# Cross-attention on one core: a head's text output and its sum from one product, normalised in rows of queries by PE transposes, and a new order on every engine

## The chip, the cores and the metric

The kernel runs on one NeuronCore of one Trainium2 chip. The metric is the device time of one execution in microseconds (us). The engines are TensorE (PE), VectorE (DVE), ScalarE (ACT), GpSimd (POOL) and SyncE (SP, which issues all the DMAs here).

## What is computed

Eight batches of 256 queries of width 320 (20 heads of 16) attend to 112 text tokens and, in a second softmax with a mask from boxes, to 8 image tokens. The two results are added, projected, and the input is added. In FP32:

```python
q = _split_heads(hidden_states @ w_q, HEADS)
k = _split_heads(text @ w_k, HEADS)
v = _split_heads(text @ w_v, HEADS)
out_text = _merge_heads(_sdpa(q, k, v))
k_ip = _split_heads(ip_h @ w_k_ip, HEADS)
v_ip = _split_heads(ip_h @ w_v_ip, HEADS)
out_ip = _merge_heads(_sdpa(q, k_ip, v_ip, mask=mask_ip))
out = out_text + IP_SCALE * out_ip
out = out @ w_out + b_out
out = out + residual
```

## The kernel before

Precision is kept with FP32R operands that are split into a high part (ACT's copy) and a low part (a subtraction on DVE or POOL), and two or three products each. The constant work comes first: weights and context are split, all keys go to DRAM, all text values stay in SBUF, the image values go through DRAM and come back repeated over the heads. Then `every_step` runs step b = 0 to 7 on each engine; each engine has its own list in program order, and semaphores join them. Step b works on four batches at once:

- for batch c = b + 1: `score_a(c, n)`, ten times (n = 0 to 9), makes scores with queries in the partitions in one of two PSUM banks (L484), and DVE's `read_a` takes the row maxima (L998) and the image scores (L1001) out. A bank may be written again when the read before last is done (`a_used`). `transpose_max` (L493) turns the maxima, ACT and DVE split them (`high_shift`, `low_shift`), and SP writes them as extra rows below the queries (`shifts`, L312). POOL, ACT and DVE make the image softmax (`image_shift`, `image_exp`, `image_sum`, `image_norm`).
- for batch b: `score_b(b, p)`, ten pairs of heads, with keys in the partitions and the maxima subtracted by the extra rows (L507); ACT takes the exponential into `probs` (L788). `text_out` (L548) multiplies values and probabilities with the heads' dimensions in the partitions, four heads side by side; `text_sums` (L562) multiplies the same probabilities with ones, so that the sum stands in each of a head's rows. ACT makes a first inverse of the sum by a logarithm and an exponential (`seed`, L827, L829), DVE refines it and multiplies (`normalise`, L1035, L1037, L1043). `transpose_ip` (L520) turns the image probabilities, which ACT and DVE split into `pip` (L796, L798, L926), `image_out` multiplies them with the image values, ACT copies the result (`image_part`), POOL adds it to the text output (`output`, L1202), ACT takes the high part (L814), POOL and DVE the low part (L1151, L1060).
- for batch b - 1: `project_out` in two halves of queries, 16 products of 320 columns (in `three`, L415, as are all the FP32R products of three terms); DVE adds the residual (L1069), SP stores.
- for batch b + 2: `project_q`, 24 products of 256 columns (L415), ACT's `high_q` (L757, L759) and DVE's `low_q` (L926), and SP stores the queries to DRAM and loads them again in the layout of the score products.

SP's list matters before step 1: the store of batch 2's queries (L297), the loads of keys and queries of batch 2 (L287, L305), which wait for that store, and only then the shift rows of batch 1 (L312), on which `score_b(1, 0)` waits. Ahead of the store stand the writes of the keys (L356) and the broadcast of the image values of batches 1 to 7 (L394).

## Time and profile before

| | |
|---|---|
| median of 2 runs | 234.5 us (234.38 to 234.62) |
| profiled execution, its own time | 233.09 us |
| its span, first to last instruction | 230.9 us |
| busy: PE, PE weight load, DVE, ACT, POOL | 193.2, 155.9, 165.4, 126.8, 90.4 us |
| share of the chain that ended last: PE, DVE, DMA, SP's queue | 43%, 22%, 13%, 13% |
| mean granted clock of TensorE | 0.927 |

Busy is the time in which at least one instruction of the engine runs. PE's matmuls are pipelined, so one product's duration is longer than its distance to the next. The chain that ended last is followed back from the last instruction, at each step to what released it. "Granted clock" is TensorE's clock as a share of 2.4 GHz.

### The profile page before, as it was taken

The page shows a single profiled execution, that of the slowest core. Times are in us where ns is not written, and L with a number is a line of the kernel's source. Part 1 is how long each engine was busy: PE and PEld are TensorE (multiplying, and loading weights), DVE is VectorE, ACT ScalarE, POOL GpSimd, SP SyncE. Part 2 cuts the span into 40 slices and gives each one's busy share as a digit, 9 for nine tenths or more (in the row PEclk, how much of TensorE's full clock was granted, in tenths as well). Part 3 has the DMA queues.
Part 4 walks back from the last instruction along what each step waited for, and adds up shares of the span by engine and source line. Part 5 has one row for each costly group of instructions (what it writes and reads, how often), then busy time and mean ns, then how long its engine had stood idle before and what let it go on. Part 6 is the DMA issues. An engine that isn't in the chain of part 4 may idle for free.

```text
span 230.9 us, 4616 instructions
## 1 busy us (share of the span) xinstructions
PE 193.2 (84%) x1608; PEld 155.9 (68%) x1608; DVE 165.4 (72%) x375; ACT 126.8 (55%) x289; POOL 90.4 (39%) x99
## 2 busy tenths in 40 slices
PE   0799999599689830999998998999999869988963
PEld 0699999598676430866957767676696747765741
DVE  0779787145756506697898899889789797479592
ACT  3652672202368205693795597389377574539740
POOL 6011050000452067264844675365482456047300
PEclk9999999979799996599999999999999995699995
DMA  6999245969578746757566657547636742010211
GB/s 215 391 303 322 84 162 146 231 165 274 119 247 200 202 134 171 223 131 167 161 203 150 170 164 210 141 135 230 172 102 192 172 151 57 0 42 25 72 44 57
DMA packets 35254, 37.73 MB, mean 163 GB/s; under 512 B 11168, under 2 KB 32416, under 8 KB 35104
## 3 DMA queue, kind: packets, MB, share of 16 engines
q1 hardware_dynamic: 35232, 37.44, 57.0%
q8 instruction: 13, 0.21, 0.4%
q14 instruction: 9, 0.07, 0.1%
HBM read 25.63 MB, written 11.47 MB: 161 GB/s over the span
## 4 chain that ended last, share of the span: by engine, by line
PE 43%; DVE 22%; DMA 13%; SPq 13%; issue 4%; ACT 3%; POOL 1%; DVEq 0%; POOLq 0%
PE bank L415 22%; DVE negmax L998 10%; DMA q_dram<-q_l 7%; PE bank L548 6%; SPq L287 5%; PE bank L562 5%; PE bank L484 4%; PE bank L507 4%; SPq L305 3%; DVE late L1037 2%; DMA k_dram<-kc_more 2%; DVE q_l L926 2%; DVE ips L1001 2%; SPq L356 2%; DVE pip L926 2%
## 5 line engine op out<-in xcount | busy, mean ns | idle before, releaser
L998 DVE TENSOR_REDUCE negmax<-bank 128x4 f32<-128x448 f32 x80 | 49.7, 621 | 19.3 <-PE bank L484 18.9
L788 ACT ACTIVATE raw<-bank 112x512 f32<-112x512 f32 x80 | 45.8, 599 | 9.7 <-PE bank L507 9.3
L1151 POOL TENSOR_TENSOR x_l<-x_raw,x_h 128x512 fp32r<-128x512 f32 x8 | 11.1, 1389 | 50.0 <-ACT x_h L731 50.0
L507 PE MATMUL bank<-key_w 100*112 100x256 f32 x80 | 16.8, 304 | 9.2 <-DMA key_w<-shift 9.2
L548 PE MATMUL bank<-raw,v 112*32 112x256 f32 x320 | 23.3, 402 | 1.3 <-DVE late L1043 1.0
L415 PE MATMUL bank<-ctx_hl,key_w 128*128 128x448 f32 x72 | 17.8, 412 | 7.4 <-DVE ctx_hl L926 7.4
L562 PE MATMUL bank<-raw,con 112*32 112x256 f32 x320 | 22.9, 394 | 0.0
L415 PE MATMUL bank<-wo_h,ctx_hl 128*128 128x320 f32 x80 | 20.4, 325 | 2.5 <-DVE ctx_hl L926 1.8
L1202 POOL TENSOR_TENSOR late<-late 128x256 f32<-128x256 f32 x20 | 14.6, 729 | 19.7 <-DVE late L1043 19.7
L827 ACT ACTIVATE log_z<-bank 128x256 f32<-128x256 f32 x24 | 9.2, 383 | 23.0 <-PE bank L562 23.0
L415 PEld LDWEIGHTS bank<-ctx_hl,key_w 128*128 128x128 f32 x72 | 15.6, 219 | 8.9 <-issue 7.4
L484 PE MATMUL bank<-key_w 96*128 96x240 f32 x80 | 18.8, 329 | 3.2 <-DVE ips L1001 2.1
L484 PE MATMUL bank<-ks,qs 96*128 96x240 f32 x80 | 17.8, 325 | 3.5 <-DMA qs<-q_dram 2.4
L415 PE MATMUL bank<-x_l,wq_h 128*128 128x256 f32 x72 | 19.9, 290 | 0.0
L507 PEld LDWEIGHTS bank<-key_w 100*112 100x112 f32 x80 | 12.3, 192 | 10.6 <-DMA key_w<-shift 9.4
L484 PEld LDWEIGHTS bank<-key_w 96*128 96x128 f32 x80 | 13.0, 208 | 9.6 <-DVE ips L1001 4.4
L507 PE MATMUL bank<-qs,ks 100*112 100x256 f32 x80 | 17.5, 306 | 1.4 <-ACT raw L788 0.7
L484 PEld LDWEIGHTS bank<-ks,qs 96*128 96x128 f32 x80 | 13.2, 214 | 7.7 <-DMA qs<-q_dram 2.6
L1037 DVE SCALAR_TENSOR_TENSOR late<-zr,late 128x256 f32<-128x256 f32 x24 | 16.9, 705 | 0.8
L415 PEld LDWEIGHTS bank<-wo_h,ctx_hl 128*128 128x128 f32 x80 | 14.1, 193 | 3.5 <-issue 2.3
L415 PE MATMUL bank<-wv_h,ctx_hl 128*112 128x320 f32 x64 | 16.0, 325 | 0.0
L548 PEld LDWEIGHTS bank<-raw,v 112*32 112x32 f32 x320 | 8.5, 113 | 10.9 <-issue 6.6
(102 smaller groups left out, 473.0 us busy)
## 6 DMA issues: line engine op xcount, KB each, us to landing
x_raw<-xT SPq DMA_DIRECT2D x8, 384.0 KB, 4.3
q_dram<-q_h SPq DMA_DIRECT2D x8, 384.0 KB, 3.9
q_dram<-q_l SPq DMA_DIRECT2D x8, 384.0 KB, 3.3
late<-x SPq DMA_DIRECT2D x8, 320.0 KB, 3.3
out<-late SPq DMA_DIRECT2D x8, 320.0 KB, 2.6
qs<-q_dram SPq DMA_DIRECT2D x12, 192.0 KB, 3.3
key_w<-q_dram SPq DMA_DIRECT2D x12, 192.0 KB, 3.4
raw<-ctxT SPq DMA_DIRECT2D x4, 448.0 KB, 5.7
```

What stands on the lines that cost most here:

```text
L287: sp.dma_start(ks[k][r:r + DH, pairs, ab, :].bitcast(F32), k_dram[blk % 2, pairs, ab, :, c, :].rearrange("p d n -> d p n")).then_inc(ks_in ...
L415: mm = pe.matmul(out_ap, lhsT, rhs, start=start and n == 0, stop=stop and n == len(products) - 1)
L484: mm = pe.matmul(a_bank[n % 2][:, 2 * KEYS * p:2 * KEYS * (p + 1)], qs[k][0:STACK, 2 * g + p, t * P:(t + 1) * P], ks[k][0:STACK, 2 * g + p ...
L507: mm = pe.matmul(banks[p % len(banks)][0:TEXT, S * ab:S * ab + S], ks[k][0:STACK + SHIFT, p, ab, 0:TEXT], qs[k][0:STACK + SHIFT, p, :], st ...
L548: mm = pe.matmul(oz_bank[(k + c) % 2][32 * j:32 * j + 32, 0:S], v[k][:, 2 * p + ab, :], probs[:, p, S * ab:S * ab + S], start=n < 4, stop= ...
L562: mm = pe.matmul(sums(b, k, c)[32 * j:32 * j + 32, :], con[0:TEXT, SUM_COLS + 32 * cols:SUM_COLS + 32 * cols + 32], probs[:, p, S * ab:S * ...
L788: nc.scalar.activation(probs[:, p, :], b_banks(b)[p % len(b_banks(b))][0:TEXT, :], ACT.Exp, scale=SCALE).then_inc(p_done, 1)
L926: sub = lambda o, a, b: nc.vector.tensor_tensor(o, a, b, ALU.subtract)
L998: nc.vector.tensor_reduce(negmax[:, t, :, 2 * g:2 * g + 2].rearrange("p a q -> p q a"), s[:, :, 0:TEXT].rearrange("p (q a) n -> p q a n", ...
L1037: nc.vector.scalar_tensor_tensor(rz[:, turn, :], zr[:], -2.0, rz[:, turn, :], ALU.add, ALU.mult).then_inc(rz_done, 1)
L1151: sub = lambda o, a, b: nc.gpsimd.tensor_tensor(o, a, b, ALU.subtract)
L1202: nc.gpsimd.tensor_tensor(on[:, c, :], ot[:, c, :], oi[:, c, :], ALU.add).then_inc(on_done, 1)
```

## The change

- **One product per head (text).** The values `vt` get a column of ones behind each head's 16 (17 columns per head, set by POOL's memset at the start), and `text_out` (new L515) reads 32 columns from the head's first on: the head's 16 outputs, its sum in row 17, and rows that aren't used. `text_sums`, `seed` and the three DVE operations per chunk are gone, as are the value copies into padded tiles (`values`).
- **Normalised in rows of queries.** ACT copies the five groups of four heads from PSUM to `tsb` in three parts (`copy_text`). PE turns the ten 128x128 blocks (`rows_first`, in `queries_first`, new L523) with a matrix that also packs the heads' 18 useful rows together. DVE takes the reciprocal of the sums, 128x40 (new L982), and multiplies 128x640 (new L984) into `on_q`. PE turns `on_q` back, six blocks (`heads_first`, new L542), into two banks and adds the image products to them there (`outputs`), so POOL's additions and ACT's `image_part` are gone. ACT takes the high part, DVE all of the low part (`high_out`, `low_out`).
- **Order.** `project_q` is one batch further ahead (b + 3), and stands after the maxima's transposes and the text product of heads 8 to 15; `project_q(2)` stands before the loop. Batch b - 1's `outputs` and `project_out` stand among the reads of a step, `project_out` behind the wait for DVE's `pip`; in steps 5 and 6, which have no `project_q`, the second half of `project_out` takes its place. In the last step the new parts run chunk by chunk, and the last store is split in two.
- **Smaller parts.** All of the split of x and of the image values is POOL's; the image value weights, the image values and their broadcast have 320 columns, not 384; the maxima go through a score bank; `t_banks` is one tensor of two banks.

```diff
-            def text_sums(b, k, c):
-                apart = sums_apart(b, c)
-                if apart:
-                    pe.wait_ge(p_done, PAIRS * b + (4, 8, 10)[c])
-                heads = chunk_heads(c)
-                for n, (j, p, ab, cols) in enumerate(heads):
-                    mm = pe.matmul(sums(b, k, c)[32 * j:32 * j + 32, :],
-                                   con[0:TEXT, SUM_COLS + 32 * cols:SUM_COLS + 32 * cols + 32],
-                                   probs[:, p, S * ab:S * ab + S],
-                                   start=apart and n < 4, stop=n >= len(heads) - 4, skip_group_check=True)
-                mm.then_inc(z_ready if apart else oz_ready, 1)
...
+            def text_out(b, part, at=None):
+                bk = at if at is not None else t_bank[part % 2]
+                pe.wait_ge(p_done, PAIRS * b + (4, 8, 10)[part])
+                if part < 2:
+                    if b:
+                        pe.wait_ge(onl_done, 2 * b - 1 + part)
+                elif at is None:
+                    pe.wait_ge(t_copied, 3 * b + 1)
+                for g in range(2 * part, min(2 * part + 2, GROUPS)):
+                    for j in range(GROUP):
+                        h = GROUP * g + j
+                        mm = pe.matmul(bk[32 * j:32 * j + 32, S * (g % 2):S * (g % 2) + S],
+                                       vt[:, b, h * VW:h * VW + 32],
+                                       probs[:, h // 2, S * (h % 2):S * (h % 2) + S],
+                                       start=True, stop=True, skip_group_check=True)
+                mm.then_inc(t_ready, 1)
+            def rows_first(bk, at, t, g):
+                return pe.matmul(bk[:, at:at + P], tsb[:, g, t * P:(t + 1) * P], con[:, HEADS_FIRST:HEADS_FIRST + P],
+                                 is_transpose=True, start=True, stop=True, skip_group_check=True)
+            def queries_first(b):
+                w = GROUP * TW
+                pe.wait_ge(t_copied, 3 * b + 2)
+                for g in range(4):
+                    rows_first(t_bank[1], w * g, 1, g)
+                pe.wait_ge(t_copied, 3 * b + 3)
+                rows_first(t_bank[1], w * 4, 1, 4)
+                for g in range(GROUPS):
+                    mm = rows_first(t_bank[0], w * g, 0, g)
+                mm.then_inc(tq_ready, 1)
...
+            def outputs(b):
+                image_ready(b)
+                pe.wait_ge(onq_done, b + 1)
+                for c in range(XC):
+                    for t in range(QT):
+                        at = S * (c % 2) + t * P
+                        heads_first(t_bank[c // 2][:, at:at + P], t, c, start=t == 0 and c != 1)
+                for c in range(XC):
+                    mm = image_out(t_bank[c // 2][:, S * (c % 2):S * (c % 2) + S], c)
+                    if c:
+                        mm.then_inc(o_ready, 1)
...
-                both(4)
-                text_out(b, k, 0)
-                both(5)
-                text_sums(b, k, 0)
-                both(6)
-                if exists(b + 2):
-                    pe.wait_ge(ql_done, 2 * (b + 3))
-                image_out(b, 0)
-                both(7)
-                image_out(b, 1)
-                both(8)
-                both(9)
-                pe.wait_ge(oi_done, 2 * b + 1)
+                def both(p, n):
+                    b_free(b, p)
+                    score_a(c, 1 - k, n)
+                    score_b(b, k, p)
+                score_a(c, 1 - k, 0)
+                score_a(c, 1 - k, 1)
+                score_b(b, k, 0)
+                score_b(b, k, 1)
+                if exists(b - 1):
+                    outputs(b - 1)
+                score_a(c, 1 - k, 2)
+                transpose_ip(b)
+                both(2, 3)
+                if exists(b - 1):
+                    pe.wait_ge(pil_done, 2 * (b + 1))
+                    project_out(b - 1, 0)
+                both(3, 4)
+                both(4, 5)
+                if exists(b - 1) and exists(b + 3):
+                    project_out(b - 1, 1)
+                both(5, 6)
+                text_out(b, 0)
+                both(6, 7)
+                both(7, 8)
+                both(8, 9)
+                score_b(b, k, 9)
                 transpose_max(c)
-                if exists(b - 1):
-                    pe.wait_ge(oi_done, 2 * b + 2)
-                    project_out(b - 1, 0)
-                    pe.wait_ge(sl_done, c + 1)
+                text_out(b, 1)
+                if exists(b + 3):
+                    if exists(b - 1):
+                        pe.wait_ge(y_done, QT * b)
+                    else:
+                        pe.wait_ge(pil_done, 2)
+                    project_q(b + 3)
+                else:
                     project_out(b - 1, 1)
-                for chunk in (1, 2):
-                    text_out(b, k, chunk)
-                    text_sums(b, k, chunk)
+                text_out(b, 2)
+                queries_first(b)
...
-            pe.wait_ge(ql_done, 4)
-            pe.wait_ge(va_done, B)
             pe.wait_ge(con_in, 16)
             transpose_max(0)
+            pe.wait_ge(ql_done, 4)
+            project_q(2)
+            pe.wait_ge(va_done, B)
...
+            def copy_text(b, part, at=None):
+                act.wait_ge(t_ready, 3 * b + part + 1)
                 if part == 0:
...
+                    if b:
+                        act.wait_ge(tq_ready, b)
+                    else:
+                        act.wait_ge(k_stored, 16 * 4 * XC)
+                n = min(2, GROUPS - 2 * part)
+                src = at if at is not None else t_bank[part % 2]
+                copy(tsb[:, 2 * part:2 * part + n, :],
+                     src[:, 0:S * n].rearrange("p (g n) -> p g n", g=n)).then_inc(t_copied, 1)
+            def high_out(b):
+                act.wait_ge(o_ready, 2 * b + 1)
+                if b:
                     act.wait_ge(out_ready, QT * b)
...
+                copy(on_h[:, 0:2, :], t_bank[0].rearrange("p (c n) -> p c n", c=2)).then_inc(onh_done, 1)
+                act.wait_ge(o_ready, 2 * b + 2)
+                copy(on_l[0:64, 2, :], t_bank[1][0:64, 0:S]).then_inc(onh_done, 1)
...
+                    probabilities(b, p)
+                copy_text(b, 0)
+                for p in range(7, PAIRS):
+                    probabilities(b, p)
+                high_shift(c)
+                copy_text(b, 1)
+                image_exp(c)
+                if exists(b + 3):
+                    high_q(b + 3, 0)
+                copy_text(b, 2)
+                if exists(b + 3):
+                    high_q(b + 3, 1)
+            def last_step(b, k):
...
+            def normalise(n, src, heads, count):
+                dve.wait_ge(tq_ready, n + 1)
+                if n:
+                    dve.wait_ge(onq_done, n)
+                    dve.wait_ge(o_ready, 2 * min(n, B - 1))
+                inv = rq[:, :, heads]
+                nc.vector.reciprocal(inv, src[:, :, :, DH]).then_inc(rq_done, 1)
+                dve.wait_ge(rq_done, n + 1)
+                nc.vector.tensor_tensor(on_q.rearrange("p t (h d) -> p t h d", d=DH)[:, :, heads, :], src[:, :, :, 0:DH],
+                                        inv.unsqueeze(3).to_broadcast([P, QT, count, DH]), ALU.mult).then_inc(onq_done, 1)
+            def low_out(b):
+                dve.wait_ge(onh_done, 2 * b + 1)
+                sub(on_l[:, 0:2, :], t_bank[0].rearrange("p (c n) -> p c n", c=2), on_h[:, 0:2, :]).then_inc(onl_done, 1)
+                dve.wait_ge(onh_done, 2 * b + 2)
+                last_chunk(t_bank[1])
+            def last_chunk(at):
+                sub(on_l[64:P, 2, :], at[0:64, 0:S], on_l[0:64, 2, :]).then_inc(onl_done, 1)
...
+                read_a(c, 0)
                 if exists(b + 2):
...
                     low_q(b + 2, 1)
...
+                read_a(c, 1)
                 if exists(b - 1):
...
+                    low_out(b - 1)
+                read_a(c, 2)
+                low_ip(b)
+                read_a(c, 3)
+                read_a(c, 4)
                 if exists(b - 1):
                     add_residual(b - 1, 0)
+                read_a(c, 5)
+                if exists(b - 1) and exists(b + 3):
                     add_residual(b - 1, 1)
...
+                for n in range(6, 2 * GROUPS):
+                    read_a(c, n)
+                image_max(c)
+                low_shift(c)
+                image_sum(c)
+                if exists(b + 3):
+                    low_q(b + 3, 0)
+                elif exists(b - 1):
+                    add_residual(b - 1, 1)
+                all_heads(b)
```

PE behind the maxima's transposes, in a full step. Before, the text product of heads 8 to 15, the sums, heads 16 to 19, their sums, and the first product of the next query projection:

```order
L548 MATMUL bank<-raw,v 32x256 [waits ot_done,pil_done,p_done]
L548 MATMUL bank<-raw,v 32x256 x7
L562 MATMUL bank<-raw,con 32x256 x8
L548 MATMUL bank<-raw,v 32x256 [waits ot_done,p_done]
L548 MATMUL bank<-raw,v 32x256 x3
L562 MATMUL bank<-raw,con 32x256 x4
L415 MATMUL bank<-x_h,wq_h 128x256 [waits xh_done,ot_done,xl_done,oi_done,sl_done]
```

After, the end of the query projection, heads 16 to 19, the ten transposes (L523), and the first products of the next step:

```order
L389 MATMUL spare<-x_l,wq_l 128x256
L515 MATMUL t_banks<-raw,vt 32x256 [waits t_copied,p_done]
L515 MATMUL t_banks<-raw,vt 32x256 x3
L523 MATMUL t_banks<-con,late 128x128 [waits t_copied]
L523 MATMUL t_banks<-con,late 128x128 x3
L523 MATMUL t_banks<-con,late 128x128 [waits t_copied]
L523 MATMUL t_banks<-con,late 128x128 x5
L458 MATMUL a_bank<-key_w 128x240 [waits sl_done,ks_in0,qs_in0]
L458 MATMUL a_bank<-key_w 128x240 x3
L484 MATMUL b_bank<-qs,ks 112x256 [waits p_done,shift_in]
L484 MATMUL b_bank<-qs,ks 112x256
```

The sums are gone, the ten transposes with two waits on ACT's copies are new, and the query projection stands ahead of them.

PE's output projection. Before, it follows the maxima's transposes:

```order
L493 MATMUL bank<-con,negmax 20x128 [waits a_max,oi_done]
L493 MATMUL bank<-con,negmax 20x128
L415 MATMUL bank<-wo_h,ctx_hl 128x320 [waits onl_done,onh_done,oi_done]
L415 MATMUL bank<-wo_l,ctx_hl 128x320
L415 MATMUL bank<-wo_h,ctx_hl 128x320
L415 MATMUL bank<-wo_h,ctx_hl 128x320 [waits onl_done,onh_done]
L415 MATMUL bank<-wo_l,ctx_hl 128x320
L415 MATMUL bank<-wo_h,ctx_hl 128x320
```

After, it stands among the score products (a_bank is read by DVE, b_bank by ACT), behind the six image transposes (L498):

```order
L458 MATMUL a_bank<-key_w 128x240 [waits a_used]
L458 MATMUL a_bank<-key_w 128x240
L498 MATMUL spare<-con,ipp 64x128 [waits ql_done,ipp_done]
L498 MATMUL spare<-con,ipp 64x128 x5
L458 MATMUL a_bank<-key_w 128x240 [waits a_used,p_done]
L458 MATMUL a_bank<-key_w 128x240
L484 MATMUL b_bank<-qs,ks 112x256 [waits p_done]
L484 MATMUL b_bank<-qs,ks 112x256
L389 MATMUL spare<-wo_h,ctx_hl 128x320 [waits onl_done,onh_done,pil_done]
L389 MATMUL spare<-wo_l,ctx_hl 128x320
```

It now waits for `pil_done`, the low part of the image probabilities, and the score products of the next reads stand behind it.

DVE from the residual on. Before, the first and second chunk's normalisation with the image sums between them:

```order
L1069 TENSOR_TENSOR late<-bank,xb 128x320 [waits y_stored,xb_done,out_ready]
L1069 TENSOR_TENSOR late<-bank,xb 128x320 [waits out_ready]
L1035 TENSOR_TENSOR zr<-bank,late 128x256 [waits seed_done]
L1037 SCALAR_TENSOR_TENSOR late<-zr,late 128x256 [waits zr_done]
L1043 SCALAR_TENSOR_TENSOR late<-bank,late 128x256 [waits oz_ready,on_done,rz_done]
L1017 TENSOR_REDUCE ipz<-ipe 128x40 [waits ipe_done]
L1021 RECIPROCAL ipr<-ipz 128x40 [waits ipp_done,ipz_done]
L1035 TENSOR_TENSOR zr<-bank,late 128x256 [waits seed_done]
L1037 SCALAR_TENSOR_TENSOR late<-zr,late 128x256 [waits zr_done]
L1043 SCALAR_TENSOR_TENSOR late<-bank,late 128x256 [waits oz_ready,rz_done]
```

After, from the lower part of the queries on, through the reciprocal and the one multiplication, into the next step's reads:

```order
L880 TENSOR_TENSOR q_l<-spare,q_h 128x512 [waits qh_done]
L982 RECIPROCAL late<-t_banks 128x40 [waits o_ready,onq_done,tq_ready]
L984 TENSOR_TENSOR late<-t_banks,late 128x640 [waits rq_done]
L943 TENSOR_REDUCE negmax<-a_bank 128x2x2 [waits ipd_done,shift_ready,a_ready]
L946 TENSOR_TENSOR ips<-a_bank,mask 128x32
L880 TENSOR_TENSOR q_l<-spare,q_h 128x256 [waits qh_done]
L943 TENSOR_REDUCE negmax<-a_bank 128x2x2 [waits a_ready]
L946 TENSOR_TENSOR ips<-a_bank,mask 128x32
L880 TENSOR_TENSOR ctx_hl<-t_banks,ctx_hl 128x512 [waits onh_done]
L880 TENSOR_TENSOR ctx_hl<-t_banks,ctx_hl 64x256 [waits onh_done]
L943 TENSOR_REDUCE negmax<-a_bank 128x2x2 [waits a_ready]
L946 TENSOR_TENSOR ips<-a_bank,mask 128x32
L880 TENSOR_TENSOR pip<-spare,pip 64x512 [waits pih_done]
```

The normalisation is two instructions directly ahead of the next step's first read, and the low part of the outputs (`ctx_hl<-t_banks`) and of `pip` stand between the early reads.

## Rows read from the trace of the kernel before

**Rows 1.** Busy time of stretches: from:to, us, each engine (instructions), clock, DMA share, GB/s
```profile
72.00:92.00 20.00, 9.52 (x96) 7.03 (x96) 9.35 (x22) 7.64 (x21) 8.02 (x11) 0.90 0.68 170
...
132.49:151.71 19.22, 18.09 (x174) 13.94 (x174) 17.07 (x41) 13.15 (x33) 10.92 (x13) 1.00 0.67 178
...
189.78:207.00 17.22, 15.84 (x114) 11.71 (x118) 11.01 (x30) 8.59 (x21) 6.62 (x7) 0.70 0.08 22
```

**Rows 2.** Groups by line and shape: busy us, mean ns, idle us before them
```profile
L998 DVE TENSOR_REDUCE negmax<-bank 128x4 f32<-128x448 f32 x80 | 49.7, 621 | 19.3 <-PE bank L484 18.9
...
L1001 DVE TENSOR_TENSOR ips<-bank,mask 128x32 f32<-128x32 f32 x80 | 14.4, 181 | 0.0
...
L926 DVE TENSOR_TENSOR pip<-bank,pip 64x512 fp32r<-64x512 f32 x8 | 5.5, 683 | 0.2
...
L926 DVE TENSOR_TENSOR q_l<-bank,q_h 128x256 fp32r<-128x256 f32 x8 | 3.3, 416 | 0.0
...
L798 ACT CAST pip<-bank 64x512 fp32r<-64x512 f32 x8 | 4.7, 584 | 0.5 <-PE bank L520 0.4
...
L759 ACT CAST q_h<-bank 128x256 fp32r<-128x256 f32 x8 | 3.0, 372 | 1.1 <-PE bank L415 0.9
...
L1021 DVE RECIPROCAL ipr<-ipz 128x40 f32<-128x40 f32 x8 | 3.2, 403 | 0.3
```

**Rows 3.** Timeline of one full step: start us, us, engine, line, operation, [idle before]
```profile
133.02 0.63 DVE L998 TENSOR_REDUCE negmax<-bank 128x4 f32<-128x448 f32 x1 [0.58 <-PE bank L484]
...
133.28 0.82 PE L520 MATMUL bank<-con,ipp 128*64 128x128 f32 x6
...
142.50 0.18 DVE L1001 TENSOR_TENSOR ips<-bank,mask 128x32 f32<-128x32 f32 x1
...
142.74 0.38 PE L493 MATMUL bank<-con,negmax 128*20 128x128 f32 x2 [0.60 <-DVE negmax L998]
...
142.87 0.39 PE L415 MATMUL bank<-wo_h,ctx_hl 128*128 128x320 f32 x1
...
145.38 1.07 PE L548 MATMUL bank<-raw,v 112*32 112x256 f32 x16
...
146.27 1.05 PE L562 MATMUL bank<-raw,con 112*32 112x256 f32 x16
...
147.38 0.64 PE L548 MATMUL bank<-raw,v 112*32 112x256 f32 x8
...
148.38 0.38 PE L415 MATMUL bank<-x_h,wq_h 128*128 128x256 f32 x1
...
151.31 0.40 PE L507 MATMUL bank<-qs,ks 100*112 100x256 f32 x2
```

**Rows 4.** Chain of waits, timeline of PE, and issues, around step 1
```profile
72.62 12.80 DMA q_dram<-q_l
...
92.03 0.77 PE L507 MATMUL bank<-key_w 100*112 100x256 f32 x2 [9.21 <-DMA key_w<-shift]
...
q_dram<-q_l SPq DMA_DIRECT2D x8, 384.0 KB, 3.3
```

**Rows 5.** Timeline of PE around four waits, and the maxima's transposes of step 6
```profile
78.73 0.64 PE L548 MATMUL bank<-raw,v 112*32 112x256 f32 x8 [0.97 <-DVE late L1043]
...
188.58 0.82 PE L520 MATMUL bank<-con,ipp 128*64 128x128 f32 x6 [0.19 <-POOL ipp L1184]
...
190.54 0.78 PE L484 MATMUL bank<-key_w 96*128 96x240 f32 x2 [1.15 <-DVE ips L1001]
...
203.02 0.38 PE L493 MATMUL bank<-con,negmax 128*20 128x128 f32 x2 [0.61 <-DVE negmax L998]
...
223.19 0.38 PE L415 MATMUL bank<-wo_h,ctx_hl 128*128 128x320 f32 x1 [1.83 <-DVE ctx_hl L926]
```

**Rows 6.** Busy time of the stretch behind 190 us
```profile
190.00:192.00 2.00, 1.46 (x7) 1.46 (x8) 1.94 (x6) 0.53 (x3) 1.61 (x3) 0.63 0.03 8
```

**Rows 7.** The page's granted clock in 40 slices of 5.8 us, in tenths
```profile
PEclk9999999979799996599999999999999995699995
```

627 lines of the change are left out of this document (240 added, 387 removed).

## The prediction

> **What bounds the kernel now.** I read the busy time by stage first, then the costs of the groups, then one step as a timeline, then the gap before step 1, then the granted clock. The eight batches run as a loop of steps, and a full step repeats every 19.2 us; in it PE is busy 18.1 us and DVE 17.1 us [rows 1]. That is not one saturated engine but two halves that alternate. In the first half DVE takes the row maxima out of the ten score banks; the first read begins at 133.02 and the last one ends at 142.68: 9.7 us [rows 3]. In the second half PE works through a fixed list while DVE has little that is urgent: the maxima's transposes at 142.74, the output projection, text products and sums from 145.38, the query projection from 148.38 to 151.31, and only then the score products that DVE reads next; 9.5 us. So an edit pays if it shortens the path of one half, and a busy total says little.
>
> **The second half after the change.** From the end of the last read (t = 0), on PE: two transposes 0.3; eight heads of text 0.9 (145.38 to 146.27 [rows 3]); the query projection 2.9 (148.38 to 151.31); four heads 0.4. The 16-row sums are gone, 1.1 + 0.4 behind the two text products, and the output projection (2.4 us, 142.87 to the text product at 145.38) is moved into the first half. Behind the last text product stands a new chain: that product starts at 4.2 and its last record ends 0.64 later, at 4.8 (147.38 [rows 3]); ACT copies 256 columns out of PSUM (0.37, the size of the q_h copy's smaller half; 512 columns are 0.58 [rows 2]), PE turns the last six 128x128 blocks, DVE takes a reciprocal and multiplies 640 elements. A 128x128 transpose of FP32 from 128 stationary columns is not in the trace. The nearest from below is the transpose with 64 stationary columns, (0.82 for six, less 0.28 for the end of the last, over 5) 0.11 us apart [rows 3]; from above I take twice that, 0.22, since twice the columns are loaded. I use 0.12, because the 320-column products with 128 stationary columns also follow each other at only 0.15 (2.4 us over 16). Six of them and their latency: 0.95. The reciprocal of 40 is 0.40 like ipr's [rows 2]; the multiplication lies between the 512-element subtraction (0.68) and 0.9: 0.8. So the first read of the next step starts at 4.8 + 0.4 + 0.1 + 0.95 + 0.4 + 0.8 = **7.4 us** (0.6 more at 0.22 a transpose), against 9.5 before. DVE's normalisation that went (three operations for each of three chunks), ACT's value copies, logarithms and exponentials, and POOL's five operations on the outputs save much engine time, but only 2.1 us of path count here.
>
> **The first half after the change.** Counted from the first read (r = 0). DVE: read 0.64 (0.62 + 0.18 with overlap: the pitch of the reads before 142.68), lower q_l half 0.42, read 0.64: 1.7. Then it wants the low part of the last batch's output. PE could start the six transposes for it only when the multiplication had ended (r = 0.05): transposes 0.75, four image products 0.5, latency 0.2, ACT's cast 0.58: 2.1. Subtractions 0.68 + 0.42: 3.2; read: 3.9; low part of the image probabilities 0.68 + 0.42 [rows 2]: 5.0. Only now may PE begin the output projection (the wait on pil_done that the order shows), and the next score products stand behind it. PE had finished what lies ahead at about r = 3.0, so **PE idles 2.0 us in every step**. Projection 1.2, score product to data 0.5: DVE reads again at 6.7, though it had been free since 5.6. Read and residual 1.1, read 0.65: 8.4; the second projection half ends near 8.6, residual 9.1, read 9.7. PE then does eight heads of text (1.0) ahead of the next score product, so data come at 10.5; three reads: **12.4 us**, against 9.7. The sum of a full step is 7.4 + 12.4 = 19.8 us, 0.6 more than now, over the three steps 2 to 4: +1.8.
>
> **Start, last steps and end.** Before step 1 PE waits 9.2 us [rows 4]: SP sits behind the query store, which took 12.8 us to land beside the broadcast of the image values. The order of SP's issues there is unchanged; the broadcast shrinks from 384 to 320 columns, 224 KB less. At the 170 GB/s at which DMA ran in that stretch [rows 1] that is 1.3 us. The bounds are 0 and 9.2, the whole wait. With a slightly smaller weight load ahead I take -1.4. In step 1 two reads are already done when the shift rows land, which hides the new chain: about -0.8 in all at the start of step 2, so 0.6 of the 1.4 goes back. Steps 5 and 6 have no query projection: first half 11.4, second 5.9, 17.3 each. Before, step 5 took 18.8 and step 6, from 189.78 to the last-batch start near 208, 18 (its clock fell; below). After the last read ACT's ten exponentials, copies and casts, some 9.4 us, set the pace and the rows-of-heads chain by chunks follows; I get 26.2 us where the kernel now has 27.9 (203.02 to 230.9, [rows 5]). Together: -0.8 + 1.8 - 1.0 (step 5 and its second half) - 2.1 (step 6 without its fall) - 1.7 = **-3.8 us**, if PE's clock stayed where it is.
>
> **The clock.** I do not expect it to. At 188.58 PE did six transposes, then waited 1.15 us, and the granted clock, at nine tenths or more until there [rows 5, 7], was 0.63 over the next two microseconds [rows 6] and 0.70 over all of step 6 [rows 1]: some 10 of its 17.2 us at the level of 1.2 GHz and not of 2.4. It was low again in the last slice of the page, behind the wait of 1.83 us ahead of 223.19. It did not fall after the wait of 0.97 us at 78.73. The changed step holds a wait of 2.0 us, longer than both that were followed by a fall, and 24 transposes, 16 of them new, most of them close to it. What a fall costs is on record: step 6 took 13.2 us from 189.78 to the transposes at 203.02, against 9.8 in a full step at full clock (133.02 to 142.74), so 3.4 us; my walk has less PE work in the slow stretch (projection 1.2, three score pairs, projection 1.2, text 1.0, of which about half runs slow), so I take 2.6. Step 1 starts cold as before, but its 2 us wait keeps PE from being busy throughout, so it stays cold longer: one fall's price for certain. I expect one or two falls in the six later steps: 2 or 3 prices, 5.2 to 7.8 us. Sum: -3.8 + 5.2 to 7.8 = +1.4 to +4.0, middle +2.7.
>
> The Trainium skill, TensorE: Matmul & The Clock Gate, Part 4: PE-mode transpose, says that a transpose does not count as PE activity for the clock as a matmul does. The fall at 190, right behind six transposes, agrees, though it doesn't prove the rule; by that rule nearly every step of the changed kernel would lose its clock, which is the first rival.
>
> The profiled execution took 233.09 us (span 230.9 and 2.2 around it), the median of the runs is 234.5; I add the change to the median: 237.2, rounded **237**. Its own range is 233 to 240.
>
> **Rivals.** (1) *Cold in every step*: six or seven prices, -3.8 + 15.6 to 18.2 = +12 to +14, 246 to 249 us. For it: the 2.0 us wait lies in each step. Against: not each of the waits of a whole microsecond was followed by a fall. It decides from four prices on (+6.6, 241). Chance 0.34 from there up. (2) *Faster*: the store lands as quickly as it otherwise does. The transfers issued ahead of 72.62 drain faster, half of the 9.2 us wait goes, and PE waits so briefly before step 1 that its clock stays: -3.8 - 3.3 = 227.4; with the full wait gone 223. For it: 12.8 us is far above the 3.3 us in which such a store lands in the median [rows 4]; against: only a tenth of the bytes of that stretch goes. The same result would come if the reads waited less than walked, since DVE's own work of the first half is 9.9 of the 12.4 us. Chance 0.26. (3) *No measurable change*: shorter second halves pay for longer first ones and no later fall comes, -3.8 + 2.6 = 233.3; it shares the 0.40 of "within 2%" with my forecast (0.25 forecast, 0.15 this).
>
> **How the numbers follow.** 2% of 234.5 is 4.7 us, about what a measurement of this kernel can tell from no change. Faster: rival 2, 0.26. Slower: rival 1, 0.34. The rest 0.40. The range leaves out the outer part of both: 226 to 246.
>
> **What would show it.** Right: the step from one maxima transpose to the next is 19.8 us where the clock is whole; PE waits about 2 us for DVE's pip subtraction ahead of the output projection; about 7.4 us pass from the last read to the next first one; the granted clock falls in two or three places; step 1 starts 1 to 2 us earlier than 92.03. Wrong: a step below 19 us (then the first half is mispriced), a wait ahead of the projection under 1 us, clock at 1.00 through steps 2 to 6, or transposes further apart than 0.2 us.

## The result and the profile of the changed kernel

| | before | changed |
|---|---|---|
| median of the runs | 234.23 us (230.11 to 235.68) | 236.37 us (234.0 to 238.51) |
| ratio | 1 | 1.017, interval 1.010 to 1.024 |
| profiled execution, its span | 233.09, 230.9 us | 236.45, 234.7 us |
| PE, DVE, ACT, POOL busy | in the table of the kernel before | 190.0, 138.4, 109.5, 65.8 us |

A ratio compares undisturbed executions of both kernels on one chip, so it isn't quite the quotient of the medians.

The change is slower by 1 to 2.4%. The step from one pair of maxima's transposes to the next is the measure by which all runs here are compared:

| us | step 1 ends | 2 | 3 | 4 | 5 | 6 | from there to the end |
|---|---|---|---|---|---|---|---|
| before | 104.27 | 19.2 | 19.2 | 19.2 | 19.0 | 22.1 | 27.9 |
| changed | 104.69 | 22.1 | 20.4 | 20.5 | 19.7 | 20.5 | 26.8 |

The first half of a step, timeline of PE from the score products of pair 2 (start, us, engine, line, operation, [idle before it and what ended it]); it answers to [rows 3]:

```profile
157.43 0.40 PE L484 MATMUL b_bank<-qs,ks 100*112 100x256 f32 x2
159.90 0.42 PE L389 MATMUL spare<-wo_h,ctx_hl 128*128 128x320 f32 x1 [2.08 <-DVE pip L880]
...
163.83 1.07 PE L515 MATMUL t_banks<-raw,vt 112*32 112x256 f32 x16
164.83 0.50 PE L458 MATMUL a_bank<-key_w 96*128 96x240 f32 x2
...
166.26 0.49 PE L458 MATMUL a_bank<-key_w 96*128 96x240 f32 x2 [0.22 <-ACT raw L766]
...
167.23 0.49 PE L484 MATMUL b_bank<-qs,ks 100*112 100x256 f32 x2 [0.24 <-ACT raw L766]
167.65 0.38 PE L468 MATMUL a_bank<-con,negmax 128*20 128x128 f32 x2
```

and DVE's timeline from there through the second half to the first read of the next step:

```profile
167.32 0.18 DVE L946 TENSOR_TENSOR ips<-a_bank,mask 128x32 f32<-128x32 f32 x1
...
173.93 0.41 DVE L982 RECIPROCAL late<-t_banks 128x40 f32<-128x40 f32 x1 [1.53 <-PE t_banks L523]
174.37 0.82 DVE L984 TENSOR_TENSOR late<-t_banks,late 128x640 f32<-128x640 f32 x1
175.11 0.62 DVE L943 TENSOR_REDUCE negmax<-a_bank 128x4 f32<-128x448 f32 x1
```

PE stands still for 2.08 us ahead of the output projection, with four score pairs, the second projection half and the text of heads 0 to 7 still to do behind it. From the last read (end 167.50) to the next first one are 7.6 us, against 9.6 (142.68 to 152.24). The page's granted clock, and then the windows behind its two late falls (columns as in [rows 1]):

```profile
PEclk9999999979799965999979999999999999559999
```
```profile
118.00:120.00 2.00, 2.00 (x11) 2.00 (x10) 0.29 (x3) 0.00 (x0) 0.00 (x0) 0.54 0.20 70
...
203.00:206.00 3.00, 3.00 (x24) 1.96 (x16) 0.77 (x3) 0.59 (x2) 0.00 (x0) 0.50 0.00 0
```

Both falls, to 1.2 GHz, begin shortly behind a 2 us wait (115.4 to 117.46, and the fall at 118.1; 196.45 to 198.52, and the fall at 200.1); the same wait in steps 3, 4 and 5 (it ends at 139.40, 159.90 and 180.31) had none. The last slices, low in [rows 7], are high.

### The profile page after: what moved, and what is told of

Read it like the earlier page. It is cut to its first block, busy times and chain, and to the rows that moved or that the text cites. A ratio compares the mean times of both kernels' runs of the same rounds, so it can differ in the third digit from the quotient of the medians.

```text
span 234.7 us, 4034 instructions
## 1 busy us (share of the span) xinstructions
PE 190.0 (81%) x1416; PEld 159.3 (68%) x1416; DVE 138.4 (59%) x318; ACT 109.5 (47%) x218; POOL 65.8 (28%) x65
## 4 chain that ended last, share of the span: by engine, by line
PE 45%; SPq 18%; DMA 14%; DVE 12%; ACT 5%; issue 4%; DVEq 0%; ACTq 0%
PE spare L389 14%; SPq L268 9%; DMA q_dram<-q_l 6%; PE t_banks L515 6%; PE b_bank L484 5%; PE t_banks L389 4%; SPq L284 4%; PE a_bank L458 3%; DVE ctx_hl L880 3%; DVE pip L880 3%; PE t_banks L542 3%; PE a_bank L389 3%; PE b_bank L389 3%; PE t_banks L523 2%; DMA key_w<-shift 2%
## 5 line engine op out<-in xcount | busy, mean ns | idle before, releaser
L766 ACT ACTIVATE raw<-b_bank 112x512 f32<-112x512 f32 x76 | 43.4, 600 | 50.6 <-PE b_bank L484 49.9
L943 DVE TENSOR_REDUCE negmax<-a_bank 128x4 f32<-128x448 f32 x80 | 49.8, 622 | 24.7 <-PE a_bank L458 23.6
L1094 POOL TENSOR_TENSOR x_l<-x_raw,x_h 128x768 fp32r<-128x768 f32 x8 | 16.0, 1997 | 94.3 <-ACT x_h L720 94.3
L389 PE MATMUL spare<-wo_h,ctx_hl 128*128 128x320 f32 x80 | 21.1, 331 | 13.7 <-DVE pip L880 13.5
L515 PE MATMUL t_banks<-raw,vt 112*32 112x256 f32 x312 | 23.3, 412 | 0.0
L458 PE MATMUL a_bank<-ks,qs 96*128 96x240 f32 x80 | 16.4, 305 | 5.3 <-DMA qs<-q_dram 4.4
L458 PE MATMUL a_bank<-key_w 96*128 96x240 f32 x80 | 18.3, 322 | 2.1 <-DVE ips L946 1.5
L484 PE MATMUL b_bank<-qs,ks 100*112 100x256 f32 x80 | 17.7, 318 | 2.9 <-DMA qs<-shift 2.2
L389 PE MATMUL spare<-x_l,wq_h 128*128 128x256 f32 x72 | 19.8, 289 | 0.0
L458 PEld LDWEIGHTS a_bank<-key_w 96*128 96x128 f32 x80 | 13.5, 212 | 5.5 <-ACT raw L766 4.5
L1137 POOL TENSOR_TENSOR xb<-late,bias 128x640 f32<-128x640 f32 x8 | 12.4, 1547 | 11.8 <-DMA late<-x 5.9
L389 PE MATMUL spare<-wo_l,ctx_hl 128*128 128x320 f32 x48 | 15.2, 318 | 0.0
```

Of the source, the lines that this page charges most:

```text
L389: mm = pe.matmul(out_ap, lhsT, rhs, start=start and n == 0, stop=stop and n == len(products) - 1, **more)
L458: mm = pe.matmul(a_bank[n % 2][:, 2 * KEYS * p:2 * KEYS * (p + 1)], qs[k][0:STACK, 2 * g + p, t * P:(t + 1) * P], ks[k][0:STACK, 2 * g + p ...
L484: mm = pe.matmul(banks[p % len(banks)][0:TEXT, S * ab:S * ab + S], ks[k][0:STACK + SHIFT, p, ab, 0:TEXT], qs[k][0:STACK + SHIFT, p, :], st ...
L515: mm = pe.matmul(bk[32 * j:32 * j + 32, S * (g % 2):S * (g % 2) + S], vt[:, b, h * VW:h * VW + 32], probs[:, h // 2, S * (h % 2):S * (h % ...
L766: nc.scalar.activation(probs[:, p, :], b_banks(b)[p % len(b_banks(b))][0:TEXT, :], ACT.Exp, scale=SCALE).then_inc(p_done, 1)
L943: nc.vector.tensor_reduce(negmax[:, t, :, 2 * g:2 * g + 2].rearrange("p a q -> p q a"), s[:, :, 0:TEXT].rearrange("p (q a) n -> p q a n", ...
```

## The experiments

**1. The wait and the transposes as causes of the falls.** Fill the wait, once with products and once with transposes:

```diff
                 both(2, 3)
                 if exists(b - 1):
+                    pe.wait_ge(onl_done, 2 * b)
+                    for _ in range(13):
+                        pe.matmul(t_bank[0][:, 0:S], wq_h[:, 0, 0:P], wq_h[:, 1, 0:S], start=True, stop=True, skip_group_check=True)
                     pe.wait_ge(pil_done, 2 * (b + 1))
```

This run is called warm; in warm_t the line in the loop is `rows_first(t_bank[0], 0, 0, 0)`, one of the row transposes.

> The changed kernel with 13 products of 256 columns added ahead of the output projection of rows 0 to 127, in the wait of 2.0 us that PE has there in every step; they write a bank that nobody reads before the text product overwrites it, so the output is the same. They start when DVE has taken the low part of the last output (158.05 in the step from 154.9) and end about 1.6 us later, ahead of the 159.9 at which the projection starts. Theory (the falls of the clock in steps 2 and 6 come of the 2.0 us wait, and cost 1.65 us in step 2, which took 22.05 us against 20.40, about 2 us in step 6 and 1.2 us behind it): the steps stay at 20.4 us, the granted clock stays at 1.00 in steps 2 to 6, and the time falls by 4 to 5 us, to about 232. Rival (the 16 new transposes bring the falls, whatever stands in the wait): the clock falls at the same two places and the time stays at 236.

> As the run before, but the 13 instructions in the wait are transposes of 128x128 blocks (the form that turns the rows of queries) instead of products; the output is the same. Theory (PE being busy is what keeps the clock, transposes or not): as the run with products, about 232 us, the clock at 1.00 in steps 2 to 6. Rival (a transpose does not count as activity for the clock): the falls stay at their two places or come more often, 236 us or more.

Measured: warm 233.42 us, ratio to before 0.999 (0.995 to 1.003); warm_t 233.62 us, 1.005 (0.998 to 1.012). The windows of steps 2 to 6, warm first:

```profile
105.00:206.00 101.00, 93.29 (x793) 75.58 (x795) 67.69 (x168) 53.22 (x110) 32.11 (x35) 1.00 0.54 148
```
```profile
105.00:205.00 100.00, 92.76 (x795) 74.72 (x797) 67.42 (x167) 53.21 (x111) 32.08 (x34) 1.00 0.54 148
```

The granted clock is 1.00 in both. In warm the steps are 20.5, 20.5, 20.5, 19.8, 19.2 us and 25.8 to the end: step 2 is 1.5 us shorter than in the changed kernel, step 6 1.4, the rest 1.0, and steps 3 to 5 are as they were. So by warm the two falls cost 3.9 us of the span. By warm_t it is 4.9, since its step 6 took 18.2 us: warm's step 6 holds a wait of PE for the shift rows of 1.39 us, which is 0.52 us in the changed kernel and absent in warm_t. Filling the wait gives back 3 us of the median; by the ratios, 1.017 against 0.999 and 1.005, it is 4.2 us with products and 2.7 with transposes, where I expected 4 to 5.

Transposes in the wait held the clock as the products did. The Trainium skill, TensorE: Matmul & The Clock Gate, Part 4: PE-mode transpose, says that a transpose doesn't count as PE activity in the same way. These two runs show no difference between the two fillings, with 13 instructions in a step; for this kernel the measurement decides.

That filling the wait helps to keep the clock is shown: no fall in the ten steps of the two traces, and a mean granted clock of a whole execution whose median over all executions is 0.941 in both kernels, against 0.928 in the changed one. The wait doesn't decide alone, though. Two kernels further down, copy_late and late_vr, keep it at 2.07 us, and behind it the clock fell in one of the five steps only, step 6. And fill2, which comes next, has no wait of PE above 0.76 us in steps 2 to 6, and its clock fell all the same, between steps 5 and 6:

```profile
184.00:188.00 4.00, 3.72 (x24) 1.84 (x24) 1.50 (x4) 2.18 (x5) 0.74 (x1) 0.59 0.82 189
```

What picks the steps stays open.

**2. The wait as lost time.** fill2 puts useful work into it:

```diff
                 score_b(b, k, 1)
+                score_b(b, k, 2)
                 if exists(b - 1):
                     outputs(b - 1)
                 score_a(c, 1 - k, 2)
                 transpose_ip(b)
-                both(2, 3)
+                score_a(c, 1 - k, 3)
+                score_b(b, k, 3)
+                text_out(b, 0)
+                score_a(c, 1 - k, 4)
                 if exists(b - 1):
                     pe.wait_ge(pil_done, 2 * (b + 1))
                     project_out(b - 1, 0)
-                both(3, 4)
...
-                text_out(b, 0)
```

with ACT's exponential 2 and `copy_text(b, 0)` moved to match.

> The changed kernel with its first half in another order: PE gives score products b2 ahead of the transposes of the last output, b3, the first text product and a4 ahead of the output projection of rows 0 to 127; ACT takes exp 2 ahead of the casts and copies the first text behind exp 3. The output is the same. Theory (the first half is long since PE waits 2.0 us for the image probabilities with 1.0 us of text and 0.5 us of scores still to do behind it, and exp 7 behind the text copy): this work fits into the wait, PE reaches the last score pair 2 us earlier, a full step takes 18.4 to 18.9 us against 20.4, the wait ahead of the projection is under 0.5 us and the clock stays: 236.4 - 5 x 1.7 - 4 = about 224, at least below 229. Rival (reads and subtractions of DVE set the pace of the first half, not PE's list): a step takes 19.9 or more, and only the clock gains: 232 to 235 us.

Measured: 232.66 us, 0.991 (0.982 to 0.999); steps 19.6, 20.3, 20.4, 18.8, 18.4. Two of the three full steps hardly moved, so my theory of them fell, and the rival's number came. Timeline of PE, and of DVE, of fill2:

```profile
153.10 0.73 PE L484 MATMUL b_bank<-qs,ks 100*112 100x256 f32 x4 [0.74 <-DMA qs<-shift]
154.28 0.49 PE L484 MATMUL b_bank<-qs,ks 100*112 100x256 f32 x2 [0.45 <-ACT raw L768]
154.60 0.82 PE L542 MATMUL t_banks<-con,late 128*128 128x128 f32 x6
```
```profile
156.55 1.14 DVE L880 TENSOR_TENSOR ctx_hl<-t_banks,ctx_hl 128x512 fp32r<-128x512 f32 x2 [1.75 <-ACT ctx_hl L795]
...
159.52 0.63 DVE L943 TENSOR_REDUCE negmax<-a_bank 128x4 f32<-128x448 f32 x1
```

The wait ahead of the projection is gone, but the transposes for the last output start 1.4 us behind DVE's normalised rows (ready at 153.2), and DVE pauses 1.75 us for what comes of them where it had paused 0.53. New theory: what bounds the first half is the chain from the normalised rows over PE and ACT to DVE, and behind it DVE's own work of 8.1 us; the shift rows are held by SP, which stands at the key loads. Two runs tell the parts apart: fill3 has `score_b(b, k, 2)` behind `outputs` again; fill3_shift has besides

```diff
                     queries(b + 2, k, 0)
-                    sp.wait_ge(b_ready, PAIRS * (b + 1))
-                    keys(b + 2, k, 0, 1)
-                    keys(b + 2, k, 1, 1)
                 if exists(b + 1):
                     shifts(b + 1, 1 - k)
                 if exists(b + 2):
+                    sp.wait_ge(b_ready, PAIRS * (b + 1))
+                    keys(b + 2, k, 0, 1)
+                    keys(b + 2, k, 1, 1)
```

> As fill2, but score product b2 stands behind the transposes of the last output again, and exp 2 behind the casts: in fill2 PE reached those transposes 0.45 us late for exp 0 and 0.74 us late for the shift rows (its queue issued them at 149.85, 3.5 us behind DVE's 146.8). The output is the same. Theory (two things hold fill2's step at 20.3 us: the transposes for the last output start 1.4 us behind DVE's normalised rows, and behind them DVE works without a pause until the last read, 8.1 us): with the 0.45 us gone a full step takes 19.6 to 19.9 us, and the shift rows still hold it; 230 to 231 us. Rival (DVE alone bounds the first half): 20.3 us as in fill2, 232.7 us.

> As fill3, and SP issues the two shift rows ahead of the four loads of keys and of the wait for the last score product, not behind them; the output is the same. Theory (SP's queue is the next bound, once the first half is shorter: it reaches the shifts 7.3 us behind the sixth score product, about 4 us after DVE has made them): the shift rows land before PE wants them, a full step takes 19.0 us (second half 7.6, first half 11.4), steps 5 and 6 18.2 and 17.6, in all 3 to 4 us less than fill3: 227 us. Rival (SP is hidden, the chain through it being only as late as the rest): as fill3 to within 0.5 us.

Measured: fill3 228.37 us, 0.978 (0.972 to 0.985), steps 19.5, 19.9, 20.3, 18.7, 17.6; fill3_shift 226.44 us, 0.968 (0.959 to 0.977), steps 19.5, 19.4, 19.5, 18.6, 17.3. PE's waits from 85 us on (total, times, longest), fill3 and then fill3_shift:

```profile
PE b_bank L484 <- DMA qs<-shift: 2.3, 2, 1.3
PE b_bank L484 <- DMA key_w<-shift: 2.2, 2, 1.4
```
```profile
PE b_bank L484 <- DMA qs<-shift: 0.7, 1, 0.7
PE b_bank L484 <- DMA key_w<-shift: 0.2, 1, 0.2
```

Both parts of the new theory hold, fill3 gaining more than I expected and the shifts less (1.9 us, not 3 to 4). A full step is now 19.5 us, where I had 19.0, against 20.4 to 20.5 in the changed kernel: of the 2 us of wait about 1 us was lost time, and the rest lay beside work of DVE that was due anyway. DVE still pauses 0.53 us once and 0.52 us twice in a step; whether that is what is left comes under 5.

**3. The pause ahead of the last pairs.** In the changed kernel PE waits 0.22 and 0.24 us behind ACT's copy of the first text product.

```diff
                 for p in range(4, 7):
                     probabilities(b, p)
-                copy_text(b, 0)
                 for p in range(7, PAIRS):
                     probabilities(b, p)
                 high_shift(c)
+                copy_text(b, 0)
                 copy_text(b, 1)
```

> The changed kernel with ACT's copy of the first text product behind the cast of the shifts and no longer between exponentials 6 and 7; the output is the same. Theory (my walk of the first half missed the wait of exp 7 behind that copy, 0.22 and 0.24 us of PE in each step at its two next score pairs): a full step at full clock takes 20.0 us against 20.45, seven steps in all -2.5 us: 234. Rival (PE's list behind the projection is the bound anyway, or the later copies hold the second half): 20.4 us and no change, 236.

Measured: 235.29 us, 1.012 (1.006 to 1.018), full steps 20.5. Timeline of copy_late:

```profile
166.93 0.49 PE L458 MATMUL a_bank<-key_w 96*128 96x240 f32 x2 [0.22 <-ACT raw L766]
167.26 0.66 PE L484 MATMUL b_bank<-qs,ks 100*112 100x256 f32 x4
168.33 0.38 PE L468 MATMUL a_bank<-con,negmax 128*20 128x128 f32 x2 [0.41 <-DVE ips L944]
```

The second pause moved: PE now waits 0.41 us for DVE's last read. The copy was on the chain of waits, and yet worth nothing: the step is as long as before, and the two intervals, 1.006 to 1.018 and 1.010 to 1.024, overlap.

**4. The 9 us ahead of step 1.** late_vr issues the broadcast of the image values of batches 2 to 7 (`load_vr(slice(2, B), vr_late_in)`, with a semaphore of its own) at the end of step 0; best is fill3_shift with the same broadcast in step 1, behind `store_queries`; before_vr and before_vr2 are the kernel before with it at that place, before_vr2 with batches 3 to 7 only.

> The changed kernel with the broadcast of the image values of batches 2 to 7 issued at the end of step 0 and not ahead of it; the output is the same. Theory (the 11.3 us that the query store of 72.11 takes to land are those of the broadcast of 1.1 MB issued ahead of it at 67.8): the store lands in 4 to 6 us, the queries of step 1 are there 5 us earlier, until the reads of the maxima and the new chain are late themselves: step 1's first score products at about 86 against 89.98, so -3 to -4 us, 233 us. Rival (the store is slow of its own packets, or other transfers take the freed time): it lands after 10 to 12 us and the time stays at 236.

Measured: 234.24 us, 0.997 (0.992 to 1.001). Chain of waits of late_vr, around step 1:

```profile
71.77 6.75 DMA q_dram<-q_l
...
86.95 11.74 DMA x_raw<-xT
98.77 0.06 ACT x_h L721
```

The query store landed in 6.75 us, not 11.27, and step 1's products came 5 us earlier. Then the load of x behind the broadcast took 11.74 us, ACT's split waited for it in front of the exponentials, and step 1 ended at 103.43: 1.3 us were left. Behind another wait of PE in this stretch (1.98 us, to 100.47) the clock fell to 0.52 over 102 to 104, and step 2 took 21.5 us. The theory holds, and so does half of the rival.

> As fill3_shift, and the broadcast of the image values of batches 2 to 7 is issued in step 1, behind that step's loads and stores of queries, not ahead of step 0; the output is the same. When it was issued at the end of step 0, step 1 began 4.9 us earlier (85.1 against 89.98), but the load of x behind the broadcast took 11.7 us, ACT's split of x waited 2.8 us for it in front of the exponentials, and only 1.3 us were left at the end of step 1. Theory (the broadcast costs what is queued behind it): nothing of step 1 is queued behind it here, so 3 to 4 us remain: 223 to 224 us. Rival (its bytes must go somewhere, and the keys of step 2 or the query store of batch 3 pay): no more than 1.3 us below fill3_shift.

Measured: 220.33 us, 0.945 (0.939 to 0.951), steps 19.5, 19.5, 19.5, 18.7, 17.0. Step 1 ended at 99.36, against 105.04 in fill3_shift. That is 6 us below fill3_shift, where I had expected 3 to 4. This kernel beats both, the one before by 5.5%. Its full steps are no shorter than that one's 19.2 us (0.8 us more over steps 2 to 4); in the two profiled executions it gains 4.9 us up to the end of step 1, 0.4 in step 5, 5.0 in step 6, where the clock of the kernel before had fallen, and 2.2 behind it.

> The kernel before the change, with the one edit that was worth 6 us on top of the changed kernel's new order: the broadcast of the image values of batches 2 to 7 is issued in step 1 behind that step's stores of queries. The output is the same. Theory (the 9.2 us that PE waits ahead of step 1 stand behind the broadcast in this kernel as in the changed one, and this is no part of the change): step 1's score products start 5 to 6 us earlier, 227 to 229 us, so the order and the broadcast together, and not the product with its sum, made the difference to 220. Rival (the broadcast is smaller in the changed kernel and its wait another): no more than 2 us, 232.

> The kernel before the change with the broadcast of batches 3 to 7 (not 2 to 7) issued in step 1, and that of batches 1 and 2 where all of it was; the output is the same. In the run before, step 1's maxima were turned at 95.8 and not at 104.3, but the broadcast then took 14.5 us to land in step 1, GpSimd waited for batch 2 of it, and PE waited 8.1 us for the shift rows in step 2: the time came back. Theory (the wait was batch 2's alone): with batch 2 in place the shift rows of step 2 wait for nothing, and 4 to 6 us stay: 228 to 230 us. Rival (in this kernel the bytes of the broadcast cost in step 1 or 2 wherever they go): 232 us or more.

Measured: before_vr 234.75 us, 0.992 (0.984 to 1.001); before_vr2, in four executions, 231.5 us against 232.8, without an interval. Both theories fell: no 4 to 6 us came. In before_vr2 step 1 ended at 94.97, 9 us earlier, and step 2 took 28.0 us. Its chain of waits, and its timeline of PE:

```profile
90.72 0.66 SPq L396
...
98.26 0.69 SPq L312
...
98.99 12.52 DMA qs<-shift
```
```profile
111.56 0.77 PE L509 MATMUL bank<-qs,ks 100*112 100x256 f32 x2 [7.84 <-DMA qs<-shift]
```

Not batch 2 was late but the shift rows: 20 KB that took 12.5 us, issued 7.5 us behind the broadcast (L396). In best they were issued 11.8 us behind a broadcast of the same 960 KB (88.90, 100.73) and held nobody. The Trainium skill, DMA: Bandwidth & Descriptors, Queues, rings and completion order, says that a DMA engine takes a queue's descriptors in the order of issue, and that the signal of completion lands behind every earlier write of that engine; these rows agree with it. That place has little to spare. In best2 (under 5), whose broadcast stands at the same place of SP's list, the shift rows were issued 11.1 us behind it (87.19, 98.31) and took 7.41 us, and PE waited 1.61 us for the loads in the same queue. Chain of waits and timeline of PE, best2:

```profile
99.04 7.41 DMA qs<-shift
```
```profile
105.45 0.73 PE L460 MATMUL a_bank<-key_w 96*128 96x240 f32 x4 [1.61 <-DMA key_w<-q_dram]
```

So the old kernel got at most 1.3 us from this place and not 6. That its steps have less room behind it is my reading and wasn't tested, nor was another place.

**5. Two steps further.** best2 puts the second projection half and both residuals one pair later; best_warm adds 11 products into the wait for the shift rows of step 0:

```diff
                 score_a(c, 1 - k, 1)
+                if b == 0:
+                    for _ in range(11):
+                        pe.matmul(b_bank[0][:, 0:S], wq_h[:, 0, 0:P], wq_h[:, 1, 0:S], start=True, stop=True)
                 score_b(b, k, 0)
```

> As best, and in the first half the output projection of rows 128 to 255 stands behind score pair 5/6 and not ahead of it, and DVE adds the residuals behind reads 5 and 6, not 4 and 5: in the run before DVE stood still 0.52 us ahead of each residual. The output is the same. Theory (DVE's pauses lengthen the first half one for one): a full step takes 18.6 to 19.0 us against 19.5, 217 to 218 us. Rival (PE's list then makes DVE wait ahead of reads 7 to 9 instead): 19.4 us or more, 220 us.

> As best, with 11 products of 256 columns added between the first two score products of step 0 for the next maxima and the first of the text, in the wait of 1.5 us for the shift rows at 65.3; they write a bank that the score product overwrites, so the output is the same. In the run before the clock was low from 68 to 81.5, right behind that wait. Theory (the wait brings this fall too): the clock stays high through step 0, which took 21.5 us, and 3 us or more are gained: 216 to 217 us. Rival (the fall comes of other short waits of step 0, or the extra products delay the score product that the shift rows release): 220 us or more.

Measured: best2 222.82 us, 0.954 (0.947 to 0.961), full steps 19.4; best_warm 221.44 us, 0.945 (0.937 to 0.953). Neither gained. In best2 a pause of 0.75 us ahead of DVE's sixth read takes the place of the two of 0.52: the full steps hardly change, so these pauses weren't the bound by themselves. Its step 2 took 22.5 us, with the wait of 1.61 us shown above and a clock of 0.55 over 107 to 110 behind it. In best_warm the clock stayed at 1.00 from 66 to 74, where best's had fallen; but PE had another wait in step 0, from 72.67 to 75.58, and the clock fell towards its end, at 75.0. Windows and timeline of PE, best_warm:

```profile
70.00:74.00 4.00, 2.20 (x24) 1.39 (x24) 2.92 (x9) 1.03 (x3) 0.00 (x0) 1.00 0.35 122
74.00:78.00 4.00, 2.42 (x10) 2.25 (x11) 1.44 (x4) 2.91 (x6) 2.94 (x3) 0.64 0.90 277
78.00:82.00 4.00, 3.95 (x26) 1.97 (x25) 1.62 (x4) 2.01 (x5) 3.38 (x4) 0.50 0.84 190
```
```profile
75.58 0.78 PE L460 MATMUL a_bank<-key_w 96*128 96x240 f32 x2 [2.91 <-ACT raw L773]
```

## Why the prediction came out right, and where its working did not

I predicted 237 us, 233 to 240 for the likeliest case and 226 to 246 in all; the median is 236.4. The total is right because two errors cancel, and that is luck: the work gained nothing where I had -3.8 us, and the clock cost less than I had. The worst errors of single lines are the first, where I had 3.3 us too much with the clock, the second, and the fourth. Step by step, in spans (us; the clock's price taken from warm):

| part | predicted | measured |
|---|---|---|
| to the first read of step 2, without and with the clock | -0.8; +1.8 | -1.5 (112.25 against 113.77) |
| steps 2 to 4 without the fall | +1.8 | +3.6 |
| step 5, first read to first read | -1.0 | -0.1 (18.15 against 18.29) |
| step 6's reads and the rest, without the falls | -3.8 | -2.1 |
| sum without the later falls | -3.8 | -0.1 |
| clock (step 1's measured price is in the first line) | +5.2 to +7.8 | +3.9 |
| sum | +1.4 to +4.0 | +3.8 |

By warm_t the falls cost 4.9 us, and the fourth line would be -3.1 and the sum without the later falls -1.1; between the two lies what can be said.

- **The second half, 7.4 us: right.** It is 7.6. The row transposes follow each other at 0.13 us (ten in 1.44, less 0.27, over 9), not above 0.22; reciprocal 0.41 and multiplication 0.82 against 0.40 and 0.8.
- **PE idles 2.0 us in every step: right** in place, releaser and size: 2.07 to 2.08 in steps 2 to 6 and 1.6 in steps 1 and 7, `DVE pip`, 13.5 us in all. That about half of it is lost time in a full step is shown by fill3_shift, not by fill2 alone.
- **The first half, 12.4 us: mis-sized.** It is 12.8 (154.70 to 167.50). Data behind the text product come at 10.7 where I had 10.5, and the last three reads take 2.1 and not 1.9. The full step is 20.4 to 20.5 and not 19.8; over three steps this is the 1.8 us that the second line misses. Ahead of copy_late I had blamed ACT's text copy for it, and that run shows that without the copy DVE's reads end no sooner.
- **Step 5, 17.3 us: mis-sized.** It is 18.15: the first half 12.1 where I had 11.4, the second 6.05 where I had 5.9. The text's 18.8 for this step before was wrong too; the trace gives 18.3 (171.49 to 189.78), and only with that is 17.3 the -1.0 of the sum. The sum's -2.1 for step 6 doesn't follow from its own numbers either: 11.4 against the 13.2 us from 189.78 to 203.02 is -1.8. The rest of the error is in step 6, where PE also waited 0.52 us for the shift rows behind SP's queue, which my walk didn't have; the shift order alone, on fill3, is worth 1.9 us.
- **The start, -1.4: right in sign, mis-sized.** Step 1's score product stands at 89.98, 2.05 us earlier (just outside the 1 to 2 of my sign), the query store landing in 11.3 us. late_vr shows that the broadcast is indeed what it stands behind.
- **One price of the clock in step 1 "for certain": wrong.** Before, the granted clock is 0.50 over 92 to 96 and 0.70 over 96 to 100; in the changed kernel, which starts at 89.98, it is back within 92 to 96 (0.72). Behind the first score product of step 1 the cold stretch is 4 us and not 6 as before: shorter and not longer, though the wait ahead of the projection is there (1.58 us, to 96.95). No price is left there.
- **One or two later falls at 2.6 us: right.** Two, for 1.5 us (step 2) and 2.4 us (step 6 and behind it) by warm, 3.4 us by warm_t. So the clock in all cost 3.9 to 4.9, and not 6.5.

**The rivals.** *Cold in every step*: three of five steps with the full wait kept 1.00, and transposes in the wait held the clock. *The store lands faster*: of the 3.3 us that it would have given beyond the forecast 0.65 came, and the reads of the first halves waited more, not less. *No change*: this is what the kernel is once the wait is filled (warm, 0.999). Its sum was 233.3 us, warm has 233.4; that they agree so closely is luck too, since the sum is made of the same -3.8 us and a price in step 1 that wasn't paid.

Of my signs, the wait ahead of the projection, the 7.4 us and the start came as said; the 19.8 us step didn't, and the falls were in two places.

## What to carry to other kernels

When work is moved from a half where an engine is busy into one where it waits, ask what stands behind its new wait on the same in-order queue: here 2 us of wait stood ahead of 1.5 us of work that was ready, and putting that work first, behind the work that releases the next engine, took the ratio from 1.017 to 0.978. Nearly half of that is the clock's: idle filling alone gave 0.999. The same work put in carelessly (fill2) gave 0.991. A pause named on the chain of waits is worth removing only if nothing else is due at the same moment; walk to the next arrival before pricing it. A large transfer that is put off costs whoever is queued behind it in its new place: it pays where nothing urgent follows, and in best2 even 11 us behind it weren't enough.

## What the runs showed that I had not expected

- Thirteen 128x128 transposes in a wait held the granted clock at 1.00 as thirteen products did (233.6 and 233.4 us).
- The same wait of 2.07 to 2.08 us, in five steps of one execution, was followed by a fall of the clock in two of them, and in copy_late and late_vr in one of five each; fill2's clock fell with no wait above 0.76 us in those steps.
- 20 KB of shift rows took 12.5 us to land behind the broadcast and the key loads (before_vr2), and 7.4 in best2, where they took 2.6 ahead of step 1 in the changed kernel (from 87.34); a load of x took 11.7 us behind such a broadcast (late_vr).
- With a wait of 1.5 us in step 0 filled, the clock stayed whole there and fell at the next wait: the time didn't change (0.945 with and without).
